# Cross attention: sums over four chunks at a time in three slots, other work moved between slots, and hats loaded later

### What is the reference?

```python
q = _layernorm(x, gamma, beta) @ Wqkv[:128].T
kv_in = _layernorm(ctx_1024, gamma, beta)
k, v = kv_in @ Wqkv[128:256].T, kv_in @ Wqkv[256:].T
q, k = _rope(q, cos, sin), _rope(k, cos, sin)
scores = jnp.einsum('bhqd,bhkd->bhqk', q, k) * SCALE + _temporal_bias(56, 1500)
attended = jnp.einsum('bhqk,bhkd->bhqd', softmax(scores), v)
```

### What was edited?

`values` runs on four chunks in slots 1, 5 and 9 where it ran on two in each even slot; `prob` has six buffers for four, and what was the second part of each key block's buffer becomes one shared buffer `kturned`. Slots 0, 4 and 8, which hold the key projections, have no maxima; slots 1, 5 and 9 have three, the third behind the sums. Transposes stand behind the sums, value projections move to slots 2, 3 and 7, and statistics, normalisations and the last cast of keys to other slots. The hats and first rows of bias are issued in period -1.

```diff
-        UNITS = (2, 2, 2, 1) * NB
+        UNITS = (3, 2, 2, 0) * NB
-        VALUES_AT = (3, 5, 7)
+        VALUES_AT = (2, 3, 7)
...
             def period(i, p):
+                if isinstance(i, int) and p == -1:
+                    first_rows()
...
                 if r == 1:
-                    positive(pe, v_out, NB * (seq(i, n) - 1) + 1)
+                    positive(pe, v_out, NB * (seq(i, n) - 1) + 2)
...
-                    for j in js:
+                    for j in js[:2]:
                         if live(i, n):
                             maxima(i, n, j)
                     if c in (0, 4, 8) and live(i, p + 2):
                         keys(i, p + 2, c // 4)
                     if c in VALUES_AT and live(i, p + 1):
                         vals(i, p + 1, VALUES_AT.index(c))
+                    if c == 6 and live(i, p + 1):
+                        pe.wait_ge(g_max, seq(i, p + 1) + 1)
...
+                        pe.transpose(psum[0:NMX, BX, 0:128], mx1[:], ident).then_inc(gT_made, 1)
+                    for d in (5, 4, 3, 2):
+                        if c == 1 and live(i, p - 1):
+                            values(i, p - 1, NC + 1 - d)
+                        if c in (5, 9) and live(i, p):
+                            values(i, p, c - d)
+                    for j in js[2:]:
+                        if live(i, n):
+                            maxima(i, n, j)
                     if c >= 9 and live(i, p + 3):
                         turn(i, p + 3, c - 9)
-                    if c == 6 and live(i, p + 1):
...
-                    for d in (2, 1):
-                        if c == 0 and live(i, p - 1):
-                            values(i, p - 1, NC - d)
-                        if c and c % 2 == 0 and live(i, p):
-                            values(i, p, c - d)
...
-            NORM_AT = (2, 2, 4, 4, 4, 5, 6, 6, 8, 8, 9, 10)
+            NORM_AT = (1, 1, 1, 4, 5, 5, 5, 5, 6, 8, 9, 9)
...
-                    if c in (3, 7, 11) and live(i, p + 2):
+                    if c in (3, 7, 9) and live(i, p + 2):
                         round_keys(i, p + 2, c // 4)
...
-            STATS_AT = (5, 6, 7, 9, 10, 11)
+            STATS_AT = (5, 5, 7, 8, 9, 9)
...
+                    for t in range(NC // 2):
+                        if STATS_AT[t] == c and later(i, p + 4):
+                            statistics(i, p + 4, 2 * t)
+                    for j in js[2:]:
+                        if live(i, n):
+                            reduce(i, n, j)
```

More of the change, by code:

```diff
@@ L801, in cross_attention @@
         xT = k.sb("b_xT", [128, 2, S])
-        kt = k.sb("b_kt", [128, NB, 2, KB])
+        kt = k.sb("b_kt", [128, NB, KB])
+        kturned = k.sb("b_kturned", [128, KB])
         khi = k.sb("b_khi", [128, 2, S], F32R)
@@ L808, in cross_attention @@
         qmax = k.sb("b_qmax", [128, 2, NH, T], F32R)
-        prob = k.sb("b_prob", [CH, 4, HQ])
+        prob = k.sb("b_prob", [CH, 6, HQ])
         mx = k.sb("b_mx", [128, NMX, NB])
@@ L870, in _ @@
         def _(sp):
-            for b in range(2):
-                for g in range(NG):
-                    sp.dma_start(stack[96:97 + 2 * HAT, b, g, :].bitcast(F32), hat_dram).then_inc(hat_put, 16)
             def bias(n, c):
@@ L881, in bias, with first_rows @@
                   .then_inc(bias_got[n % 2][c % QC], 16)
-            for n in range(2):
-                for c in range(QC):
-                    bias(n, c)
+            def first_rows():
+                for b in range(2):
+                    for g in range(NG):
+                        sp.dma_start(stack[96:97 + 2 * HAT, b, g, :].bitcast(F32), hat_dram).then_inc(hat_put, 16)
+                for n in range(2):
+                    for c in range(QC):
+                        bias(n, c)
             def next_context(i, n, r):
@@ L932, in period @@
                         next_queries(i, p + 2)
-                    if c == 3 and (p - 1) % 2 and live(i, p - 1):
+                    if c == 4 and (p - 1) % 2 and live(i, p - 1):
                         sums(i, p - 1)
@@ L953, in values @@
                                        vx[:, n % 2, c, VH * VW * g:VH * VW * g + 32],
-                                       prob[:, c % 4, OC * g:OC * (g + 1)],
+                                       prob[:, c % 6, OC * g:OC * (g + 1)],
                                        start=(c == 0 and half == 0), stop=(c == NC - 1), skip_group_check=True)
@@ L1000, in vals @@
                     pe.wait_ge(m_made, seq(i, n) + 1)
-                elif not isinstance(i, int) or n + 1 < B:
-                    pe.wait_ge(k_crossed, NB * (seq(i, n) + 1) + r + 1)
                 elif r == 1:
                     pe.wait_ge(v_out, NB * seq(i, n) + 1)
+                elif not isinstance(i, int) or n + 1 < B:
+                    pe.wait_ge(k_crossed, NB * (seq(i, n) + 1) + 1)
                 for c in range(PIECE):
@@ L1034, in period @@
                         vals(i, p + 1, VALUES_AT.index(c))
+                    if c == 6 and live(i, p + 1):
+                        pe.wait_ge(g_max, seq(i, p + 1) + 1)
+                        if live(i, p + 2):
+                            pe.wait_ge(k_crossed, NB * seq(i, p + 2) + 2)
+                        else:
+                            pe.wait_ge(v_out, NB * seq(i, p + 1) + 2)
+                        pe.transpose(psum[0:NMX, BX, 0:128], mx1[:], ident).then_inc(gT_made, 1)
[7 more added lines that the diff above has]
+                            maxima(i, n, j)
                     if c >= 9 and live(i, p + 3):
                         turn(i, p + 3, c - 9)
-                    if c == 6 and live(i, p + 1):
-                        pe.wait_ge(g_max, seq(i, p + 1) + 1)
-                        pe.wait_ge(v_out, NB * seq(i, p + 1) + 2)
-                        pe.transpose(psum[0:NMX, BX, 0:128], mx1[:], ident).then_inc(gT_made, 1)
-                    for d in (2, 1):
-                        if c == 0 and live(i, p - 1):
-                            values(i, p - 1, NC - d)
-                        if c and c % 2 == 0 and live(i, p):
-                            values(i, p, c - d)
             periods(pe, period)
-            values(0, B - 1, NC - 2)
-            values(0, B - 1, NC - 1)
+            for d in (4, 3, 2, 1):
+                values(0, B - 1, NC - d)
         @block.scalar
@@ L1064, in round_keys @@
                     positive(act, g_made, NU * (seq(i, n) - 1))
-                act.copy(khi[:, n % 2, r * KB:(r + 1) * KB], kt[:, r, 0, :]).then_inc(k_hi, 1)
-            NORM_AT = (2, 2, 4, 4, 4, 5, 6, 6, 8, 8, 9, 10)
+                act.copy(khi[:, n % 2, r * KB:(r + 1) * KB], kt[:, r, :]).then_inc(k_hi, 1)
+            NORM_AT = (1, 1, 1, 4, 5, 5, 5, 5, 6, 8, 9, 9)
             def period(i, p):
@@ L1072, in period @@
                         act.wait_ge(s_made, NC * seq(i, p) + c + 1)
-                        positive(act, pv_made, NC * seq(i, p) + c - 3)
-                        act.activation(prob[:, c % 4, :].rearrange("p (a c) -> p a c", a=2),
+                        positive(act, pv_made, NC * seq(i, p) + c - 5)
+                        act.activation(prob[:, c % 6, :].rearrange("p (a c) -> p a c", a=2),
                                        psum[0:CH, 2 * (c % 2):2 * (c % 2) + 2, 0:HALF], ACT.Exp).then_inc(e_made, 1)
-                    if c == 1 and live(i, p - 1):
+                    if c == 2 and live(i, p - 1):
                         out(i, p - 1)
@@ L1086, in period @@
                            .then_inc(v_out, 1)
+                    for t in range(NC):
+                        if NORM_AT[t] == c and later(i, p + 3):
+                            normalise_chunk(act, start, seq(i, p + 3), (p + 3) % 2, t)
                     if c >= 9 and live(i, p + 3):
@@ L1094, in period @@
                                        bias=W("beta"), scale=W("gamma")).then_inc(xT_out, 1)
-                    for t in range(NC):
-                        if NORM_AT[t] == c and later(i, p + 3):
-                            normalise_chunk(act, start, seq(i, p + 3), (p + 3) % 2, t)
-                    if c in (3, 7, 11) and live(i, p + 2):
+                    if c in (3, 7, 9) and live(i, p + 2):
                         round_keys(i, p + 2, c // 4)
@@ L1117, in rotate @@
             def rotate(i, n, r):
-                t, rope = kt[:, r, :, :], tab[:, :, r * KB:(r + 1) * KB]
+                rope = tab[:, :, r * KB:(r + 1) * KB]
                 dve.wait_ge(k_made, NB * seq(i, n) + r + 1)
                 positive(dve, k_split, NB * (seq(i, n) - 1) + r + 1)
-                dve.tensor_tensor(t[:, 0, :], psum[:, BX, 0:KB], rope[:, 0, :], ALU.mult).then_inc(k_rot, 1)
-                dve.stream_shuffle(mask=partner, out=t[:, 1, :], in_=psum[:, BX, 0:KB]).then_inc(k_crossed, 1)
+                positive(dve, k_sum, NB * seq(i, n) + r)
+                dve.tensor_tensor(kt[:, r, :], psum[:, BX, 0:KB], rope[:, 0, :], ALU.mult).then_inc(k_rot, 1)
```

(15 more changed lines are left out.)

### Where does the old version spend its time?

How to read it: one execution, slowest core, us unless ns; L and a number is a source line. 1 busy time by engine, 2 the same in 40 slices (tenths; PEclk the granted TensorE clock), 3 DMA queues, 4 the chain that set the end, 5 groups by cost and what they waited for, 6 DMA issues and landing times. The chain is left out here.

```text
span 1147.0 us, 32197 instructions
## 1 busy us (share of the span) xinstructions
PE 971.0 (85%) x11036; PEld 708.2 (62%) x11036; DVE 809.6 (71%) x1930; ACT 760.3 (66%) x1269; POOL 762.2 (66%) x674
## 2 busy tenths in 40 slices
PE   6985378999999999999999999999999998653680
PEld 4544146766777777766777777767777777443460
DVE  6554388888778888888778888888888863277224
ACT  5543237877787887887787887887788875321334
POOL 6632378878888877878888877878888863010660
PEclk9886589999999999999999999999999999885695
DMA  7101645666776667666666666666676566451114
GB/s 220 56 17 33 111 112 141 161 173 161 185 177 173 174 165 177 160 167 161 183 174 178 171 169 176 160 168 162 180 171 181 144 148 157 165 210 33 34 41 102
DMA packets 82856, 167.22 MB, mean 146 GB/s; under 512 B 25418, under 2 KB 46570, under 8 KB 82296
## 3 DMA queue, kind: packets, MB, share of 16 engines
q1 hardware_dynamic: 80952, 163.36, 55.2%
q0 software_dynamic: 1280, 2.30, 0.7%
q10 hardware_dynamic: 576, 0.92, 0.2%
HBM read 80.58 MB, written 11.86 MB: 81 GB/s over the span
## 5 line engine op out<-in xcount | busy, mean ns | idle before, releaser
L1114 DVE TENSOR_REDUCE b_mx<-psum 128x1 f32<-128x500 f32 x672 | 427.6, 671 | 119.6 <-PE psum L1019 113.3
L1074 ACT ACTIVATE b_prob<-psum 125x896 f32<-125x896 f32 x384 | 352.1, 918 | 111.4 <-PE psum L969 110.2
L1019 PE MATMUL psum<-b_khi,b_qmax 128*128 128x500 f32 x672 | 247.3, 421 | 38.2 <-DVE b_mx L1114 32.0
L969 PE MATMUL psum<-b_qstack,b_stack 123*125 123x224 f32 x1536 | 260.9, 293 | 4.1 <-DMA b_qstack<-bias_nodes 2.4
L969 PEld LDWEIGHTS psum<-b_qstack,b_stack 123*125 123x125 f32 x1536 | 199.5, 188 | 43.5 <-issue 33.2
L1181 POOL TENSOR_TENSOR b_kt<-b_kt,tab 128x500 f32<-128x500 f32 x96 | 120.4, 1254 | 120.9 <-DVE b_kt L1122 120.9
L952 PEld LDWEIGHTS psum<-b_prob,cross_vx 125*32 125x32 f32 x6144 | 140.6, 110 | 86.6 <-issue 79.9
L202 ACT ACTIVATE xin<-xin,ctx_shift,ctx_rstd 125x128 f32<-125x128 f32 x384 | 170.3, 488 | 28.2 <-POOL ctx_shift L194 28.2
L952 PE MATMUL psum<-b_prob,cross_vx 125*32 125x112 f32 x6144 | 187.6, 262 | 1.5 <-ACT b_o L1057 0.9
L1174 POOL TENSOR_TENSOR b_qstack<-b_qs,ct 96x896 fp32r<-96x896 f32 x96 | 159.7, 1678 | 0.0
L1019 PEld LDWEIGHTS psum<-b_khi,b_qmax 128*128 128x128 f32 x672 | 112.9, 193 | 74.2 <-DVE b_mx L1114 68.6
(11 more groups left out here) (201 smaller groups left out, 983.1 us busy)
## 6 DMA issues: line engine op xcount, KB each, us to landing
b_stack<-b_khi SPq DMA_DIRECT2D x256, 187.5 KB, 3.1
b_qstack<-bias_nodes SPq DMA_DIRECT2D x384, 91.0 KB
xin<-ctx_in SPq DMA_DIRECT2D x96, 256.0 KB, 3.6
b_stack<-b_klo SPq DMA_DIRECT2D x128, 187.5 KB, 3.5
c_w<-w SPq DMA_DIRECT2D x2, 2048.0 KB, 12.1
o_sums<-b_o SPq DMA_DIRECT2D x16, 224.0 KB, 3.1
c_o<-o_sums SPq DMA_DIRECT2D x4, 896.0 KB, 7.7
b_qs<-xq_split SPq DMA_DIRECT2D x96, 28.0 KB, 1.9
```

Of the source, the lines that this page charges most:

```text
L969: mm = pe.matmul(psum[0:CH, 2 * (c % 2) + g // 2, GC * (g % 2):GC * (g % 2 + 1)], stack[0:97 + 2 * HAT, n % 2, g, c * CH:(c + 1) * CH], qs ...
L1019: pe.matmul(psum[:, BK + (seq(0, n) * NU + j) % 2, 0:KB], qmax[:, n % 2, :, :].rearrange("p h q -> p (h q)")[:, 128 * m:128 * (m + 1)], kh ...
L1074: act.activation(prob[:, c % 4, :].rearrange("p (a c) -> p a c", a=2), psum[0:CH, 2 * (c % 2):2 * (c % 2) + 2, 0:HALF], ACT.Exp).then_inc( ...
L1114: dve.tensor_reduce(mx[:, m, r:r + 1], psum[:, BK + (seq(0, n) * NU + j) % 2, 0:KB], AX.X, ALU.max)\
```

### What were the times without the change?

| | |
|---|---|
| time, median of 3 | 1144.38 us (1144.05 to 1152.05) |
| the profiled execution's own time, and its span | 1148.77 us, 1147.0 us |
| busy over the span: PE, DVE, ACT, POOL | 971.0, 809.6, 760.3, 762.2 us |
| busy from 500 to 700 us: PE, DVE, ACT, POOL | 191.94, 164.21, 160.84, 160.70 us of 200 |
| granted TensorE clock from 500 to 700 us | 1.00 |
| first and last scores start | 176.8 us, 987.3 us |
| DMA of the hats issued | 120.0 to 122.5 us |

### Did it help?

Slower: a run takes 2.7% more time than it did.

The changed kernel takes 1183.72 us (median of 4, 1181.57 to 1184.3) against 1148.22 us in the same series; the ratio is 1.0269, with a 95% interval of 1.023 to 1.0309. It is slower by 2.7%.

A forecast was written before the change was run, and what follows sets the result against it. TensorE was taken to set the pace in the steady part, at 25.90 us per element. The terms summed as 1144 - 33 - 20 + 35 - 2 = about 1125 us, range 1102 to 1147.

The forecast's parts named there:

- the second gain: TensorE's 0.75 us wait for the next maxima behind VectorE's rotation mostly goes: perhaps 0.7 us per element, 20 us.
- The switching term: On TensorE, three runs of narrow sums per element instead of six save about 1.0 us per element, about 33 us.
- The new waits: Key projections (0.3 us each, three per element), third maxima behind statistics, and exponentials wait: 1.1 us per element, 35 us.
- The strongest way to the other side: ScalarE, casting the last keys two slots earlier, blocks on GpSimd's sum, holding exponentials and transposes 1 us more: about 1155 us.
- The later hats: At the start, where the engines are mostly idle, the later hats may give some microseconds, taken as 2 us.

### Why was the prediction wrong?

**Main cause.** The change left the three slots with key projections without maxima. VectorE then runs dry until each projection is done (82.9 us between 300 and 820 us where it was 20.0 us), has seven maxima to take in the next three slots, and TensorE, with two PSUM banks for them, waits: 2.55 us per element instead of 1.65 us. Putting one maximum back into each of those slots, with all else as changed, took the kernel from 1183.72 to 1157.9 us, about 26 us of the 35 us lost; the same grouping put alone into the kernel before made it 1220.59 us, its period 27.91 us instead of 25.87 us.

**The step that failed** is the second gain: "With no maxima in the keys' slots most of this goes, perhaps 0.7 us per element, 20 us." I took one wait of 0.75 us behind a rotation as caused by the maximum in front of that rotation. The maximum in the keys' slot was work that VectorE did while TensorE made the projection; without it the same work stands in a queue later. The term was -0.7 us per element, and the waits for maxima measured +0.9 us. Over some 31 elements that difference of 1.6 us is about 50 us, most of the 59 us between the 1125 us forecast and the 1183.72 us measured.

**The switching term was about right, but it is not a gain by itself.** I took 1.0 us per element for three runs of sums instead of six. The idle time put down to issue fell from 3.9 to 2.7 us per element; this includes weight loads that stand behind a running key projection, so the size of the switching alone is open. Yet with the runs of four alone the kernel took 1184.98 us, as much as with the whole change: transposes and value projections then waited for VectorE's shuffle (21.6 and 19.2 us between 300 and 820 us), in time that a pair of sums had covered. With the changed places of value projections and transposes, the old grouping of maxima and the old order of ScalarE and GpSimd the kernel took 1138.98 us, 1% under before, its period 0.5 us shorter. That it is the runs of four that pay there is likely but not shown: no run has those places without them, and the waits for maxima fell there as well, from 1.65 to 0.8 us.

The Trainium skill, TensorEngine Tiling (Array Packing), § Key Properties, says that a change of tiling mode drains TensorE. The traces agree as far as they go: in the kernel before, the weight loads idle 0.17 us behind each run (20.7 us in 121 places), and leaving a run costs 0.13 us by the starts.

**The new waits were sized about right in sum, and partly for the wrong reason.** I took 1.1 us, where the pieces that I sized come to 1.5 us (0.3 us at three key projections and in two slots with statistics). Waits on the shared bank rose from 1.1 to 2.3 us per element. But the statistics ahead of the third maximum, to which I gave 0.3 us in each of two slots, cost nothing: with them behind it the kernel took 1185.74 us. The key projections' own waits for the copy of values rose little (12.8 to 16.9 us in the window); value projections (13.1 us) and transposes (9.0 us), which had none of that size, wait now.

**The strongest way to the other side** was ScalarE held up by GpSimd's sum at the cast of the last keys. Putting ScalarE's and GpSimd's order back in the changed kernel left it at 1183.76 us, so it isn't the cause of the loss. ScalarE is held up by GpSimd, but mainly at another step, the normalisations moved to slot 1: 37.8 us between 300 and 820 us, before 15.0 us. The order matters once the maxima are back: 1157.9 us with the changed order, 1138.98 us with the old; which of its moves does it was not separated. A cost that lies behind a larger one showed only after that one was taken away.

**The later hats**, for which I took 2 us, stand in no run by themselves. From the first transpose of cross attention to the first scores the changed kernel took 57.4 us, before 56.8 us. But with the maxima in the old grouping two kernels with the later hats took 53.0 and 53.7 us there, and with the new grouping and the early hats it was 60.2 us. So the later hats, or moves that go with them, seem to give about 3 us, and the grouping takes them back.

What remains open is what the kernel of 1138.98 us would take without its wait for the last normalisation, 0.64 us in front of the last transposes of an element; that wasn't tried.

### What carries over to other kernels?

When two engines hand work to each other through two buffers, an idle gap on one of them is not always removed by taking work out of the slot in front of it: ask what the other engine does meanwhile, and how much work is queued for it. Grouping work on one engine to save its switching also takes away what had covered other latencies, so each piece that stood between a producer and its reader has to be given a replacement. And of a bundle of moves, put each back by itself in both directions: here one part alone cost twice the whole loss, another as much as the whole, and a third was hidden until the first was gone. Where a wait has several conditions, look at when each was met before believing the name that the profile gives.

### What was not expected of the hardware?

A VectorE step on 12 elements per partition took 0.17 us or up to 1.7 us, by what GpSimd was doing. First the changed kernel with the maxima back, both engines; then GpSimd in the kernel before:

```profile
516.63 1.69 POOL L1182 TENSOR_TENSOR b_qmax<-q_high,ct 128x896 fp32r<-128x896 f32 x1
516.67 1.69 DVE L172 TENSOR_TENSOR ctx_square<-ctx_stats 125x12 f32<-125x12 f32 x1
518.39 0.17 DVE L174 SCALAR_TENSOR_TENSOR ctx_apart<-ctx_apart 125x12 f32<-125x12 f32 x1
```

```profile
514.91 1.29 POOL L1189 TENSOR_TENSOR b_klo<-b_kt,b_khi 128x500 fp32r<-128x500 f32 x1 [0.86 <-ACT b_khi L1065]
```

The small step has two inputs in SBUF and ends when GpSimd's large one does; the next, with GpSimd idle, takes 0.17 us. In the kernel before, the squaring step of 1.11 us that I had counted as VectorE's own work ends at 516.23 us, GpSimd's step at 516.20 us; in the changed kernel the same squaring takes 0.17 us. So some 0.94 us of it, in the chain in front of the wait of 0.75 us from which I worked out the second gain, was a wait as well. The Trainium skill, SBUF — State Buffer, § SBUF: two separate sides, says that a VectorE step with two SBUF inputs and a GpSimd step that reads SBUF share a pair of ports, held for a whole instruction by whichever starts first. This trace agrees: 1.69 us on both, GpSimd's step having started 0.04 us earlier.
